# Two expert layers with twelve slots for gathered rows in place of four, and TensorE's blocks written out

### Which function is being tuned?

```python
x = x + 0.5 * _L1_ffn_ref(_layernorm(x, axis=-1), router_w, w1, w2)

def _L1_ffn_ref(x, router_w, w1, w2):          # E = 8 experts, K = 2, N = 8192 tokens, H = 128, F = 512
    xf = x.reshape(-1, H)
    capacity = int(CAP_RATIO * N * K / E) + 1
    probs = jax.nn.softmax(xf @ router_w.T, axis=-1)
    k_probs, k_idx = jax.lax.top_k(probs, K)
    k_probs = k_probs / jnp.sum(k_probs, axis=-1, keepdims=True)
    ...                                        # tokens beyond an expert's capacity are dropped
    h = jax.nn.silu(jnp.einsum('ech,ehf->ecf', buf, w1))
    out_buf = jnp.einsum('ecf,efh->ech', h, w2)
    pair_out = out_buf[flat_e, slot] * keep[:, None].astype(x.dtype)
    combined = jnp.sum(pair_out.reshape(N, K, H) * k_probs[..., None], axis=1)
    return combined.reshape(B, T, H) + x
```

### Which lines change?

In the two layers that fetch result rows between their blocks, `rows` gets twelve slots, so GpSimd may be twelve blocks ahead; the first result gathers of each part come eight blocks later (`LEAD` is 13 for 5), which leaves 5 of 48 result gathers until after the last block in the third layer, and 58 of 128 in place of 42 in the fourth. In the fourth layer the ring of fetched result tiles grows from eight to sixteen. TensorE's 71 blocks are written out in both layers. The slots of `y_sb` and of the weights stay as they are.

```diff
             AHEAD = 4
-            rows = rsb("rows", [P, AHEAD, 2, D])
+            FETCHED = 12 if add else AHEAD
+            rows = rsb("rows", [P, FETCHED, 2, D])
...
-            rows_loaded = [rsem(f"rows_loaded{u}") for u in range(AHEAD)]
+            rows_loaded = [rsem(f"rows_loaded{u}") for u in range(FETCHED)]
...
-            LEAD = 5
+            LEAD = FETCHED + 1
             LAG_ADD = 2
-            RINGS = 8
+            RINGS = 16 if out is not None else 8
...
             def after(u, used):
-                return (u + 1) % AHEAD, used + (u + 1) // AHEAD
+                return (u + 1) % FETCHED, used + (u + 1) // FETCHED
...
                 def load(b):
-                    wait(pool, rows_used, b - AHEAD + 1)
+                    wait(pool, rows_used, b - FETCHED + 1)
                     for r in range(2):
-                        pool.indirect_dma_start(rows[:, b % AHEAD, r, :], None, c.rows_in,
+                        pool.indirect_dma_start(rows[:, b % FETCHED, r, :], None, c.rows_in,
                                                 bass.IndirectOffsetOnAxis(source[:, 2 * b + r:2 * b + r + 1], 0)
-                                                ).then_inc(rows_loaded[b % AHEAD], 16)
+                                                ).then_inc(rows_loaded[b % FETCHED], 16)
...
                 turn(0, 0, 0)
-                all_blocks(pe, step)
+                if not add:
+                    all_blocks(pe, step)
+                else:
+                    for b in range(NBLK):
+                        step(b, b % 2, b % FETCHED, b // FETCHED, first=(b == 0), last=(b == NBLK - 1))
                 down(NBLK - 1, 0)
```

### What did one profiled run look like?

How to read it: one execution, slowest core, us unless ns; L and a number is a source line. 1 busy time by engine, 2 the same in 40 slices (tenths; PEclk the granted TensorE clock), 3 DMA queues, 4 the chain that set the end, 5 groups by cost and what they waited for, 6 DMA issues and landing times. The chain is left out here.

```text
span 3485.1 us, 44028 instructions
## 1 busy us (share of the span) xinstructions
PE 2670.4 (77%) x12436; PEld 1902.6 (55%) x12436; DVE 2219.4 (64%) x4048; ACT 1566.2 (45%) x2687; POOL 2012.3 (58%) x1639
## 2 busy tenths in 40 slices
PE   5788885997688888447888688878887876497773
PEld 4677774444577777436778233333332334386662
DVE  6655553786745555584233499999999997832323
ACT  5433333784533333233233566767576644332221
POOL 0466663232066666324665389999999785156665
PEclk9999997998699999658999799999999998698887
DMA  6111111110411111341222388888888884222223
GB/s 179 39 40 40 40 39 40 44 29 7 121 39 41 39 40 39 85 126 46 68 70 63 120 304 286 294 299 306 281 300 296 297 303 151 64 66 65 75 70 80
DMA packets 287327, 429.80 MB, mean 123 GB/s; under 512 B 59196, under 2 KB 196799, under 8 KB 287200
## 3 DMA queue, kind: packets, MB, share of 16 engines
q1 hardware_dynamic: 251744, 357.54, 31.0%
q0 software_dynamic: 35456, 70.86, 8.2%
HBM read 367.71 MB, written 62.39 MB: 123 GB/s over the span
## 5 line engine op out<-in xcount | busy, mean ns | idle before, releaser
L710 POOL DMA_INDIRECT m_rows<-rows_in,m_source x568 | 554.3, 976 | 657.9 <-SPq L607 209.5
L764 PE MATMUL m_Y_ps<-m_own,m_hid 128*128 128x128 f32 x4544 | 595.1, 287 | 202.7 <-ACT m_hid L805 105.7
L764 PEld LDWEIGHTS m_Y_ps<-m_own,m_hid 128*128 128x128 f32 x4544 | 558.9, 201 | 227.6 <-issue 79.7
L1636 POOL TENSOR_TENSOR s_dBu<-s_du,s_B_row 128x1024 f32<-128x1024 f32 x256 | 602.7, 2360 | 125.5 <-DVE s_dA L1959 78.2
L1671 PE MATMUL s_y_ps<-s_prod,ident 128*128 128x512 f32 x1024 | 525.4, 639 | 185.7 <-DVE s_prod L1966 185.1
L748 PE MATMUL m_A_ps<-m_rowsT,m_own 128*128 128x256 f32 x2272 | 585.1, 391 | 28.5 <-issue 17.3
L1959 DVE TENSOR_TENSOR_SCAN s_dA<-s_dA,s_dBu 128x1024 f32<-128x1024 f32 x256 | 585.5, 2287 | 9.6 <-ACT s_dA L1776 9.6
L748 PEld LDWEIGHTS m_A_ps<-m_rowsT,m_own 128*128 128x128 f32 x2272 | 423.8, 198 | 85.7 <-issue 28.5
L800 ACT ACTIVATE m_act_a<-m_A_ps,m_own 128x256 f32<-128x256 f32 x568 | 231.9, 473 | 508.5 <-PE m_A_ps L748 397.4
L717 POOL DMA_INDIRECT rows_by_token<-m_y_sb,m_target x284 | 309.0, 1088 | 252.0 <-DVE m_y_sb L859 185.9
L1671 PEld LDWEIGHTS s_y_ps<-s_prod,ident 128*128 128x128 f32 x1024 | 183.7, 197 | 495.0 <-DVE s_prod L1966 289.8
(11 more groups left out here) (251 smaller groups left out, 3634.7 us busy)
## 6 DMA issues: line engine op xcount, KB each, us to landing
s_B_row<-s_bc_rows SPq DMA_DIRECT2D x256, 512.0 KB
s_C_row<-s_bc_rows SPq DMA_DIRECT2D x256, 512.0 KB
rows_out<-m_y_sb SPq DMA_DIRECT2D x142, 128.0 KB
rows_in<-m_xs SPq DMA_DIRECT2D x64, 256.0 KB, 2.3
m_rows<-rows_in,m_source POOLq DMA_INDIRECT x568
s_got<-rows_by_token SPq DMA_DIRECT2D x16, 512.0 KB
m_got<-rows_by_token SPq DMA_DIRECT2D x32, 256.0 KB, 4.1
rows_by_token<-m_y_sb,m_target POOLq DMA_INDIRECT x284
```

The costliest lines, as they stand in the source:

```text
L710: pool.indirect_dma_start(rows[:, b % AHEAD, r, :], None, c.rows_in, bass.IndirectOffsetOnAxis(source[:, 2 * b + r:2 * b + r + 1], 0)).the ...
L764: ins = nc.tensor.matmul(Y_ps[slot][:, r, :], hid[:, slot, f, at(r, P)], own[:, slot, W2 + f * D:W2 + (f + 1) * D], start=(f == 0), stop=( ...
L1636: nc.gpsimd.tensor_tensor(dBu[q % RING][:, :], du[s % 2][:, h, :], B_row[q % RING][:, :], ALU.mult).then_inc(dBu_ready, 1)
```

### How long did it take before?

| | |
|---|---|
| median of three executions | 3485.67 us (3477.27 to 3485.92) |
| profiled execution, its own time | 3487.09 us |
| its span in the profile | 3485.1 us |
| TensorE matmuls, busy | 2670.4 us (77%), 12436 instructions |
| VectorE, busy | 2219.4 us (64%) |
| GpSimd, busy | 2012.3 us (58%), 1639 instructions |
| ScalarE, busy | 1566.2 us (45%) |
| gathers of block rows (L710), all layers | 568, 976 ns each on GpSimd |
| gathers of result rows (L670) | 176, 960 ns each on GpSimd |
| silu of the two L1 layers (L805), idle before it | 501.3 us |

### What did the forecast say?

GpSimd was taken as slowest engine in the fourth layer, level with TensorE in the third. Gains of 77 and 35 us gave 3374 us; 16 us taken off the gain made 3390 us, 8 times in 10 between 3350 and 3465.

### What happened to the run time?

Run time stayed within half a per cent, up by 0.44%.

The changed kernel takes 3499.91 us (median of ten, 3496.36 to 3505.4) against 3485.75 us before (3477.27 to 3490.18). The ratio is 1.0044, with a 95% interval of 1.0034 to 1.0054: slower by 14 us, where I had forecast 96 us less.

The account below looks back on a forecast made before the run.

Parts of the forecast that it names:

- That TensorE waits for rows, and GpSimd is the limit: GpSimd slowest in the fourth layer (5.0 us of gathers a block), level with TensorE in the third; four slots make it wait.
- That the slots give 77 us in the fourth layer: Fourth layer from TensorE's block 24: 325 us before, 248 us after (198 gathers of 1.25 us), 77 us less.
- That the slots give 35 us in the third layer: Third layer: 55 blocks lose up to 0.85 us less each, 45 us, less about 10 us for five late gathers.
- That sixteen more late gathers cost nothing, and the tail stays: Fourth layer's end: the sixteen more late gathers run while TensorE still works; no cost was put on them.
- The way to the other side: Third and fourth layers: written-out TensorE blocks stall for instructions, 36 stalls or 260 us, about 3590 us; slower overall had 0.14.
- The chances: Whole kernel: faster by over 0.3% 0.80, within 0.3% 0.06, slower 0.14.

Follow-up runs that it names:

- the four traces with four slots: Kernel before; with TensorE's blocks written out alone; fourth layer's result gathers last; more GpSimd work in the fourth layer: 3485.75, 3480.02, 3499.55, 3513.78 us.
- the kernel with products: Kernel before plus, in the fourth layer, one GpSimd product a block in blocks 8 to 16, two unread gathers in 17 to 25: 3513.78 us.

### Why was the prediction wrong?

The main cause: while GpSimd issues indirect gathers without a pause, TensorE's results come late. In the fourth layer each gather beyond two in a 3.7 us block costs TensorE about the 1.25 us that it takes GpSimd; in the third, with three gathers a block, the third one costs about 0.9 us (4.6 us a block for 3.73). A longer lead takes no gather away. It puts sixteen more of them into a row at the start of the third layer and fourteen at the start of the fourth, which costs 20.8 and 18.2 us. With sixteen and eighteen more still, in a kernel of twenty slots, the second block was another 21.0 and 25.0 us later, and the kernel took 3541.85 us.

**That TensorE waits for rows, and GpSimd is the limit.** This step failed. I had read 6.3 us a block as a GpSimd that is too slow, with 5.0 us of work a block, and is hampered by its four slots for the rest. But an engine that waits for a free slot is ahead. In the changed kernel GpSimd works on block 43 when block 28's result is copied, and TensorE still has its gap (ScalarE waits 7.25 us for it, 7.28 before), with 204 matmul records in 50 us for 205 before. The 1.3 us between 6.3 and 5.0, which I put down to the slots, were the sign: in that time GpSimd was waiting for TensorE, and not TensorE for GpSimd. With products between its gathers, at two gathers a block, GpSimd was busy for 30.8 of 35 us and TensorE for all 35; with four gathers a block and no products TensorE got through 62 records in 30 us. I had also counted the gap at its length alone: after it the granted clock is 0.50 and sixteen matmuls take 3.75 us for 1.95.

**That the slots give 77 us in the fourth layer** (198 gathers at 1.25 us, with TensorE keeping up, for the 325 us of before). They give none: its blocks take 392.9 us for 391.1 before. Counting tells why. Between the second block's copy and the last, the kernel before issues 222 gathers, which is 84 above two for each of the 69 blocks, or 105 us; the blocks took 110 us more than 69 times 3.73. In the changed kernel it issues 208 gathers, which is 70 above two a block, or 87.5 us, and the blocks took 93 us more. The fourteen gathers that are gone there had moved to the start, where they cost 18.2 us. When the result gathers of this layer all came last, its blocks took 298.9 us.

**That the slots give 35 us in the third layer** (up to 0.85 us less for each of 55 blocks, and 10 us back for late gathers). This failed as well, and it is mainly here that the kernel loses. Sixteen gathers more at the start are 20.8 us. From the second block's copy to the last, sixteen fewer are left, but little comes back: the four traces with four slots took 309.1, 300.9, 303.4 and 302.4 us for it, the two with twelve slots from the start 296.2 and 303.1. With twelve slots the last ten blocks have hardly a gather left and take 3.71 us each, no less than blocks with two gathers; the room for free gathers in them goes unused. Kernels with four slots have one gather a block there, at 3.7 to 4.0 us. From the first gather to the last copy the kernels with four slots took 333.2, 323.6, 327.4 and 326.5 us, those with twelve 341.1, 348.0 and 343.8: 17 us more in the mean, with 7 to 10 us between kernels of the same number of slots. With about 3 us of the fourth layer that makes 20 us; the changed kernel was 14 us slower in the timed executions, and the two others with twelve slots (TensorE's blocks in a loop; a lead that grows) 24 and 26 us. So the direction is accounted for and the size about, the share of each layer only roughly.

**That sixteen more late gathers cost nothing, and the tail stays.** Right: 53.1 us from the fourth layer's last copy to the end, for 52.7. In its last thirteen blocks, where these gathers now run with no gathers of rows beside them, a block takes 3.85 us.

**The way to the other side.** I had named one way to a slower kernel: written-out blocks that stall for their instructions, at 3590 us. The direction came true, the reason did not: TensorE's blocks written out alone gave a ratio of 0.9987 (0.9969 to 1.0005), and the rest of the change without them 1.0068 (1.0049 to 1.0088).

**The chances.** I took 16 us off the gain because the rows did not say what stopped TensorE. That doubt was about the main term, not about a tenth of it, and should have stood in the chances.

### What carries over to other kernels?

An engine that waits for a free buffer is ahead, and more buffers did not help the engine behind it here. Before adding them, look in the trace for what the consumer lacks while the producer waits. If GpSimd gathers by indirect DMA beside a busy TensorE, count the gathers of each block and spread them: here two in 3.73 us were free, and each further one, a row of prefetches included, cost TensorE 0.9 to 1.4 us, a part of it through the lower clock after each gap. A transfer that is moved between the blocks is hidden only if the blocks do not get longer by it; putting all such gathers of the fourth layer behind its last block made this kernel only 0.4% slower.

### What was unexpected of the hardware?

TensorE's signals come late while GpSimd issues gathers 0.30 us apart, though a few come within the row, and the rest come soon after it stops: 4.6 us after a row of 32, 3.9 us after one of 24. Which resource the two share is open; no run here parts the making of the transfers from their landing, or the matmuls' work from their signals. It is not rows that TensorE waits for, as GpSimd is up to twelve blocks ahead in the gaps. With 2.5 us of gathers and 1.2 us of pause in each block nothing was seen of it (140 of 140 us busy).

Beside GpSimd's product of two 128x1024 tiles a copy by VectorE that takes 0.42 us elsewhere took up to 3.28 us (at 3098.51), and here 2.50 us, in the timeline of the kernel with products:

```profile
3109.12 2.37 POOL L733 TENSOR_TENSOR m_spare<-m_spare 128x1024 f32<-128x1024 f32 x1
3109.28 2.50 DVE L859 COPY m_own<-m_packs 128x512 f32 x1
```

TensorE did not feel it there.
